# Relative-position attention: rows written in halves, and the row minimum of even units subtracted on VectorE

## The diff under test

Each write to `bd_rows` now takes one query block of two heads (2 x 128 rows of 513 values, each 2,052 bytes in a row) as soon as it is copied, so there are 128 writes of half the size. Two semaphores count four of them each in place of one a head. The extra product on TensorE and its constant are gone; VectorE subtracts an even unit's minimum in place, right after the `negate` of the odd unit behind it. On VectorE `norm` runs before the step's `negate`, not after it.

```diff
-        def rows(h):
-            return padded[h // 4 % 3, h % 4, :].rearrange("(p c) -> p c", c=QB * ROW)
+        def rows(n):
+            it, hp, r = pair_place(n)
+            return padded[it % 3, 2 * hp:2 * hp + 2, :].rearrange("h (p r j) -> p h r j", r=QB, j=ROW)[:, :, r, :]
...
-                def write(h):
-                    last = h // 2 * QB + QB - 1
-                    if last < EARLY:
-                        sp.wait_ge(s_row, last // 2 + 1)
-                        sp.wait_ge(s_row_early, last // 2 + 1)
+                def write(n):
+                    it, hp, r = pair_place(n)
+                    if n < EARLY:
+                        sp.wait_ge(s_row_early if n % 2 else s_row, n // 2 + 1)
                     else:
-                        sp.wait_ge(s_row, last + 1 - EARLY // 2)
-                        if last - QB < EARLY:
-                            sp.wait_ge(s_row_early, EARLY // 2)
-                    sp.dma_start(rows(h), staged[:, h % 4, :, :].rearrange("p r j -> p (r j)")
-                                 ).then_inc(w_land[h % 4], 16)
+                        sp.wait_ge(s_row, n + 1 - EARLY // 2)
+                    sp.dma_start(rows(n), staged[:, 2 * hp:2 * hp + 2, r, :]).then_inc(w_land[hp], 16)
...
                 def read(h):
-                    act.wait_ge(w_land[h % 4], 16 * (h // 4 + 1))
+                    act.wait_ge(w_land[h % 4 // 2], 16 * QB * (h // 4 + 1))
...
+                def shift(n):
+                    v.wait_ge(s_neg, n + 1)
+                    v.tensor_scalar(neg[:, n % NEGS, :], neg[:, n % NEGS, :], nmax[:, n % NEGS:n % NEGS + 1], None,
+                                    ALU.subtract).then_inc(s_sub_even, 1)
...
                 for s in range(N + 4 + LAG + 4):
+                    if s >= 10 and s % 4 == 2 and (s - 10) // 4 < HEADS:
+                        norm((s - 10) // 4)
                     if s < N:
                         negate(s)
+                        if s % 2:
+                            shift(s - 1)
...
-                    if s >= 10 and s % 4 == 2 and (s - 10) // 4 < HEADS:
-                        norm((s - 10) // 4)
...
                 def turn(n):
-                    if n % 2:
-                        pe.wait_ge(s_sub, n // 2 + 1)
-                    else:
-                        pe.wait_ge(s_neg, n + 1)
-                        pe.wait_ge(neg_eye, 1)
+                    pe.wait_ge(s_sub if n % 2 else s_sub_even, n // 2 + 1)
                     if n >= 2:
                         pe.wait_ge(s_exp, n - 1)
                     for j in range(QB):
-                        last = pe.matmul(psT[n % 2][:, j * P:(j + 1) * P], neg[:, n % NEGS, j * P:(j + 1) * P],
-                                         ident[:], start=j == 0, stop=n % 2 == 1 and j == QB - 1, is_transpose=True)
-                    if n % 2 == 0:
-                        last = pe.matmul(psT[n % 2].rearrange("k (j q) -> k j q", j=QB),
-                                         nmax[:, n % NEGS:n % NEGS + 1].to_broadcast([P, P]),
-                                         minus[:].rearrange("k (a q) -> k a q", a=1).to_broadcast([P, QB, P]),
-                                         start=False, stop=True)
+                        last = pe.transpose(psT[n % 2][:, j * P:(j + 1) * P], neg[:, n % NEGS, j * P:(j + 1) * P],
+                                            ident[:])
                     last.then_inc(s_tr, 1)
```

More of the change, by code:

```diff
@@ L243, in self_attention @@
         neg = sb("neg", [P, NEGS, S])
-        nmax = sb("nmax", [P, NEGS], F32R)
+        nmax = sb("nmax", [P, NEGS])
         probT = sb("probT", [P, 2, 4, QB, P])
@@ L248, in self_attention @@
         rinv = sb("rinv", [P, 2, 4])
-        minus = sb("minus_ident", [P, P], F32R)
         psA = [psum[:, k, :] for k in range(2)]
@@ L262, in self_attention @@
         s_row_early = sem("s_d_rows_early")
-        w_land = [sem(f"s_rows_written{k}") for k in range(4)]
+        w_land = [sem(f"s_rows_written{k}") for k in range(2)]
         r_land = [sem(f"s_bd_read{k}") for k in range(RING)]
@@ L277, in self_attention @@
         zeroed = sem("s_zeroed")
-        neg_eye = sem("s_minus_ident")
+        s_sub_even = sem("s_shifted_even")
         s_kz = sem("s_key_band")
@@ L315, in _ @@
             def _(sp):
-                def write(h):
-                    last = h // 2 * QB + QB - 1
-                    if last < EARLY:
-                        sp.wait_ge(s_row, last // 2 + 1)
-                        sp.wait_ge(s_row_early, last // 2 + 1)
-                    else:
-                        sp.wait_ge(s_row, last + 1 - EARLY // 2)
-                        if last - QB < EARLY:
-                            sp.wait_ge(s_row_early, EARLY // 2)
-                    sp.dma_start(rows(h), staged[:, h % 4, :, :].rearrange("p r j -> p (r j)")
-                                 ).then_inc(w_land[h % 4], 16)
-                for h in range(HEADS):
-                    write(h)
-                    if h == 7:
+                def write(n):
+                    it, hp, r = pair_place(n)
+                    if n < EARLY:
+                        sp.wait_ge(s_row_early if n % 2 else s_row, n // 2 + 1)
+                    else:
+                        sp.wait_ge(s_row, n + 1 - EARLY // 2)
+                    sp.dma_start(rows(n), staged[:, 2 * hp:2 * hp + 2, r, :]).then_inc(w_land[hp], 16)
+                for n in range(N // 2):
+                    write(n)
+                    if n == 15:
                         for dst, src in ((c["wf"][:], t["wf"]), (c["bf"][:], t["bf"].to_broadcast([P, D])),
@@ L354, in shift @@
                     pool.tensor_scalar(neg[:, n % NEGS, :], neg[:, n % NEGS, :],
-                                       nmax[:, n % NEGS:n % NEGS + 1].bitcast(F32), None,
+                                       nmax[:, n % NEGS:n % NEGS + 1], None,
                                        ALU.subtract).then_inc(s_sub, 1)
@@ L367, in _ @@
                 pool.memset(ksz[:].bitcast(F32), 0.0).then_inc(kz_zero, 1)
-                pool.tensor_scalar(minus[:], ident[:], -1.0, None, ALU.mult).then_inc(neg_eye, 1)
                 pool.memset(vz[:], 0.0).then_inc(zeroed, 1)
@@ L372, in _ @@
                 pool.wait_ge(kz_zero, 1)
-                pool.wait_ge(neg_eye, 1)
                 pool.wait_ge(zeroed, 2)
@@ L405, in row_pair @@
                     if r == 0 and it:
-                        act.wait_ge(w_land[2 * hp], 16 * it)
-                        act.wait_ge(w_land[2 * hp + 1], 16 * it)
+                        act.wait_ge(w_land[hp], 16 * QB * it)
                     act.activation(staged[:, 2 * hp:2 * hp + 2, r, 1:ROW], psD, ACT.Copy).then_inc(s_row, 1)
@@ L468, in row_pair @@
                     if r == 1 and it:
-                        v.wait_ge(w_land[2 * hp], 16 * it)
-                        v.wait_ge(w_land[2 * hp + 1], 16 * it)
+                        v.wait_ge(w_land[hp], 16 * QB * it)
                     v.tensor_copy(staged[:, 2 * hp:2 * hp + 2, r, 1:ROW], bank).then_inc(s_row_early, 1)
```

## What the kernel has to compute

```python
q = (xn @ Wq + bq).reshape(b, s, H, HD)
k = (xn @ Wk + bk).reshape(b, s, H, HD)
val = (xn @ Wv + bv).reshape(b, s, H, HD)
p = (pe @ Wpos).reshape(s, H, HD)
AC = jnp.einsum('bihd,bjhd->bhij', q + u, k)
BD = jnp.einsum('bihd,jhd->bhij', q + v, p)
BD = _relative_shift(BD)      # a column of zeros in front, reshaped to (s+1, s), first row dropped
attn = jax.nn.softmax((AC + BD) / math.sqrt(d), axis=-1)
out = jnp.einsum('bhij,bjhd->bihd', attn, val).reshape(b, s, d)
```

## The kernel as it stood

| what | value |
|---|---|
| median of 3 runs | 835.08 us (831.39 to 838.88) |
| the profiled execution | 839.28 us, span 837.1 us |
| TensorE matmul busy | 725.8 us (87%) |
| VectorE, ScalarE, GpSimd busy | 550.0, 571.1, 329.9 us |
| the extra product (line 572) | 128 times, 61.3 us busy |
| `weigh` waits for the norm (line 497) | 23.0 us |
| GpSimd's subtraction (line 354) | 128 times, mean 1567 ns |
| VectorE adding two 128x512 tiles in SBUF (line 1278) | mean 719 ns |
| rows written | 64 transfers of 1026.0 KB, median 12.6 us to landing |
| rows read back | 64 transfers of 1024.0 KB, median 10.9 us to landing |

### One profiled run, no edit

The page is one execution under the profiler, slowest core; times in us unless marked ns, Lnnn a source line. Parts: engine busy times, 40 slices in busy tenths (PEclk is TensorE's granted clock), DMA queues, the critical chain, the costliest instruction groups (busy, mean ns, idle before and its releaser), DMA issues. The chain is left out here.

```text
span 837.1 us, 16643 instructions
## 1 busy us (share of the span) xinstructions
PE 725.8 (87%) x5868; PEld 535.2 (64%) x5868; DVE 550.0 (66%) x1359; ACT 571.1 (68%) x868; POOL 329.9 (39%) x351
## 2 busy tenths in 40 slices
PE   5439999899998999898988986699968999999993
PEld 3116666666666666665656863488866888888882
DVE  6416555555555555555555648888777888888877
ACT  4335677676676777666765434699847888888882
POOL 0305566555665556545656763122410221122200
PEclk9758999999999999999999997799978999999997
DMA  3499999999999999999999420000000000000001
GB/s 111 134 249 383 318 333 284 343 284 335 320 299 322 307 341 268 343 296 316 262 326 269 165 78 0 1 2 0 2 0 1 26 26 26 25 25 1 24 1 50
DMA packets 31057, 144.35 MB, mean 172 GB/s; under 512 B 4827, under 2 KB 12303, under 8 KB 14607
## 3 DMA queue, kind: packets, MB, share of 16 engines
q1 hardware_dynamic: 20671, 75.31, 29.3%
q10 hardware_dynamic: 10320, 68.16, 24.9%
HBM read 75.17 MB, written 68.29 MB: 171 GB/s over the span
## 5 line engine op out<-in xcount | busy, mean ns | idle before, releaser
L481 DVE CUSTOM_DVE_ANT_0 neg<-psum,bd 128x512 f32<-128x512 f32 x256 | 176.7, 690 | 187.6 <-PE psum L557 176.0
L354 POOL TENSOR_SCALAR neg<-neg,nmax 128x512 f32<-128x512 f32 x128 | 200.6, 1567 | 202.9 <-DVE nmax L481 202.9
L408 ACT ACTIVATE staged<-psum 128x1024 f32<-128x1024 f32 x121 | 124.3, 1027 | 103.9 <-PE psum L545 85.4
L415 ACT ACTIVATE probT<-psum 128x512 f32<-128x512 f32 x256 | 152.2, 595 | 48.9 <-PE psum L572 28.7
L569 PE MATMUL psum<-ident,neg 128*128 128x128 f32 x1024 | 154.2, 273 | 2.1 <-POOL neg L354 1.4
L569 PEld LDWEIGHTS psum<-ident,neg 128*128 128x128 f32 x1024 | 127.6, 141 | 32.6 <-issue 11.5
L557 PE MATMUL psum<-ksz,qus 128*128 128x512 f32 x256 | 141.0, 551 | 5.9 <-DVE nmax L481 5.9
L1251 DVE TENSOR_TENSOR hl<-hf,hh 128x512 fp32r<-128x512 f32 x128 | 93.0, 758 | 22.1 <-ACT hh L1207 22.0
L1203 ACT ACTIVATE hf<-psum,b 128x512 f32<-128x512 f32 x128 | 88.6, 692 | 22.7 <-PE psum L1346 13.5
L588 PE MATMUL psum<-probT,vz 128*32 128x128 f32 x2048 | 70.4, 275 | 33.0 <-DVE attn L497 23.0
L1207 ACT ACTIVATE hh<-psum,b 128x512 fp32r<-128x512 f32 x128 | 87.6, 685 | 0.0
(11 more groups left out here) (171 smaller groups left out, 1154.0 us busy)
## 6 DMA issues: line engine op xcount, KB each, us to landing
bd_rows<-staged SPq DMA_DIRECT2D x64, 1026.0 KB, 12.6
bd<-bd_rows ACTq DMA_DIRECT2D x64, 1024.0 KB, 10.9
w<-in_w SPq DMA_DIRECT2D x16, 256.0 KB, 3.0
out<-final SPq DMA_DIRECT2D x4, 256.0 KB, 2.0
wst<-in_wst SPq DMA_DIRECT2D x1, 520.0 KB, 6.8
xr<-in_x ACTq DMA_DIRECT2D x2, 256.0 KB, 4.2
xr<-in_x SPq DMA_DIRECT2D x2, 256.0 KB, 4.0
pick<-in_pick SPq DMA_DIRECT2D x1, 512.0 KB, 3.8
```

What stands on the lines that cost most here:

```text
L354: pool.tensor_scalar(neg[:, n % NEGS, :], neg[:, n % NEGS, :], nmax[:, n % NEGS:n % NEGS + 1].bitcast(F32), None, ALU.subtract).then_inc(s ...
L408: act.activation(staged[:, 2 * hp:2 * hp + 2, r, 1:ROW], psD, ACT.Copy).then_inc(s_row, 1)
L415: act.activation(probT[:, blk % 2, n % 4, :, :], psT[n % 2].rearrange("p (j i) -> p j i", j=QB), ACT.Exp, scale=-1.0).then_inc(s_exp, 1)
L481: v.tensor_tensor_reduce(neg[:, n % NEGS, :], psA[n % 2], bd[:, h % RING, n % QB, :], -SCALE, HUGE, ALU.add, ALU.min, nmax[:, n % NEGS:n % ...
```

## A guess before measuring

TensorE and DMA were taken as almost level limits in the attention: -14 us plus 0 to 24 if DMA is a hard limit, -40 or better if not, weighed to 821 us; range 788 to 854 us.

## Timing with the edit

New time over old: 1.0854, so slower.

The changed kernel takes 906.92 us (904.29 to 911.14) against 836.74 us for the kernel before: a ratio of 1.0854, 95% interval 1.0783 to 1.0925. It is 70 us slower. The last `negate` starts at 549.7 us of the span where it started at 483.3 us, and what follows takes 354 us in both, so the whole loss lies in the attention. Ten of these 66 us have passed when the first `negate` starts, at 73.4 us against 63.2. Ratios leave out executions in a slower state, which medians count: of the kernel with the new computing and the old writes one execution took 1,129 us, its median is 813.8 us, and that of the other three 809.5 us.

A forecast was written before the change was run, and what follows sets the result against it.

The forecast's parts named there:

- the price of the writes: DMA writes in the attention: rows of 2,052 bytes instead of 8,208 cost 0 to 12% more, 0 to 24 us.
- the forecast's own sum of 420 us: DMA in the attention: 64 heads write and read back 131 MB, at 312 GB/s 420 us, about the attention's time.
- the forecast's way to the other side: Short unaligned rows slow the writes by 12%, DMA sets the pace: 850 us; slower by over 1% had chance 0.29.
- its own terms (835 - 14 + 24): Whole kernel, if DMA is a hard limit: -14 us plus 0 to 24 us for dearer writes.
- near both limits: Most of the attention: TensorE busy 182 of 200 us, DMA engines busy 0.98 at 312 GB/s, almost level.
- 2% more, 8 us: Attention before its last 20 us: idle DMA share allows a gain of only 2% of 400 us, 8 us.
- The 64 us of TensorE time: TensorE: 41 us from 128 extra products dropped, plus 23 us of waits for the norm that should mostly vanish.
- the bound of 0.72 us: VectorE: 128 added passes over SBUF of at most 0.72 us, 92 us, fitting since it is idle 44%.

## Looking back

### Why the prediction was wrong

The forecast was 821 us, with at most 854 us; it was 906.92 us.

**The main cause is how the written rows lie in HBM.** The change cuts each 8,208-byte row of a write into four of 2,052 bytes, so that only every fourth row starts on a multiple of 16 bytes, where each did before; such rows are called uneven here. With them the DMA engines moved 276 GB/s over 200 to 400 us at a busy share of 0.98, against 312 GB/s before. ScalarE waited 102 us for written rows to land before it could reuse their tile, and TensorE behind it. Two runs carry this. The new writes alone, on the computing of before, took 885.9 us, 6.1% more than the kernel before. And the whole change with rows of 2,064 bytes in place of 2,052 (which leaves out the shift, and changes nothing else in sizes or order) took 777.2 us: 130 us less (126 by the ratios) for 12 bytes more.

**The step that failed is the price of the writes.** The forecast said that they would cost 0 to 12% more, the DMA work 0 to 6%, 0 to 24 us. It took that from the weight loads late in the kernel, 57 ns per KB against 51 ns for the large writes, which it read as packets of about 1 KB. They were reads of 512 and 2,048 bytes on engines that were nearly idle (a share of 4.7%), so they could say nothing of uneven rows under load. Small rows as such indeed cost no time here: even rows of 2,048 bytes took 776.2 us and rows of 8,192 bytes 773.9 us. The typical packet was not mispriced either: the median 2,048-byte weight packet took 84 ns, and the median written row of 2,052 bytes 85 ns. What the forecast lacked is the slow packets: a tenth of the written rows took 212 ns or more, so the mean was 126 ns, against 90 ns with rows of 2,064 bytes. Measured, the writes' queue needed 61.8 us of an engine per MB, 22% above the 50.8 us of before, and the reads 4% more; as DMA work that is 13%, or 55 us in the forecast's own sum of 420 us, and the new writes alone cost 52.6 us. "Short unaligned rows" stood in the forecast's way to the other side, but with the same 12% and priced at 850 us, where its own terms (835 - 14 + 24) give 845.

**That the kernel stood near both limits was right, but the share was read too hard.** The forecast took the DMA share of 0.98 to allow 2% more, 8 us, "unless the busy share overstates". It does: with the old writes and the new computing a share of 0.99 went with 336 GB/s, and that kernel took 813.8 us, 19.6 us less than before and not 14.

**The 64 us of TensorE time were too many, but near as a sum without DMA.** With rows of 8,192 bytes (again without the shift) the old computing took 821.8 us and the new 773.9 us, some 52 us once each is set against the kernel before on its own chip. VectorE's extra pass took 0.54 us and not the bound of 0.72 us, and it fitted, as forecast. GpSimd's subtraction went from 1,567 to 1,679 ns, and no run shows what that costs by itself.

**The forecast added the two parts, and they don't add.** The computing gains 19.6 us with the old rows and costs 21 us with the new. Put on the new writes one step after another, the norm's earlier place gained 25 us (885.9 to 861.1), VectorE's pass, with TensorE still making a product of zeros, cost 4 us or nothing (865.5), and leaving out that product cost 41 us (906.9). In the run with the product ScalarE's stops for landing were 66.8 us and not 102.1, the clock was 0.93 and not 0.87 between 60 and 500 us, and DMA moved 294 GB/s and not 275. A lighter TensorE meeting a DMA limit thus lost more than it had saved. Whether the clock, the timing of reads against writes or something else leads is open. It isn't the breadth of the wait: with a semaphore for each small write in place of one for four, the time was 903.7 us. Nor do the steps add in every order: taken from the whole change, the norm's earlier place was worth nothing (904.6 us without it).

Also open: why rows of 2,052 bytes cost 47 us less when the heads are read back from their first byte (859.6 us), while that start makes no difference at 2,064 bytes (776.5 and 777.2 us); whether it is the start or the length of a row that must be even, since both were changed together; what holds up some packets and not others; and why rows of 8,208 bytes, a multiple of 16 as 2,064 is, went with longer landing times (12.6 us against 5.2 us with 8,192 bytes, where the heads were also read back from their first byte).

The Trainium skill, DMA: Bandwidth & Descriptors, section "How a descriptor splits into AXI transactions", says that a descriptor is cut at 256-byte boundaries and that one which starts off such a boundary pays for bytes that are fetched and not used. Taken for writes as well, which the page doesn't say, that rule would by our estimate make 2,064-byte rows, most of which start off a boundary, cost about as much as 2,052-byte rows; this case's runs don't agree, with 777.2 us against 906.9 us. The section "Why small descriptors are slow (HBM only)" puts a fixed overhead on each packet; with rows of 2,048 bytes against 8,192 the DMA share was 1.03 against 0.95 (200 to 300 us), which agrees, and the time differed by 2 us.

### What to carry to other kernels

Before a write to HBM is split, look at what its new rows start on and how long they are, not only at their size: rows of 2,048, 2,064 and 2,112 bytes (776 to 778 us) were as good as rows of 8,192 (773.9 us), and rows of 2,052 bytes took 906.9 us. A price taken from other transfers holds only for their direction, their starts and the load on the engines; look up what sizes their packets really had, and look at how they spread and not only at the mean. When two parts of a change meet the same limit, measure them apart and together; here a gain of 20 us turned into a loss of 21 us. The new computing with the old large writes, one head at a time, took 807.2 us, 3.5% less than the kernel before.

### What the runs showed of the hardware

- The busy share of the DMA engines stood at 0.98 to 1.01 with 276, 312, 336 and 359 GB/s, according to the rows and the demand. Landing times told more: 5.2 us for 1,024 KB in rows of 8,192 bytes (313 GB/s, share 0.82) and 12.6 us for 1,026 KB in rows of 8,208 (312 GB/s, share 0.98), with different starts of the reads.
- Uneven rows in HBM slow the mean and not the median: written packets of 2,052 bytes took 85 ns in the median and 126 ns in the mean, those of 2,064 bytes 85 and 90 ns.
- The side of HBM mattered most: with the SBUF rows on 64-byte multiples the changed kernel took 900.0 us, with the HBM rows on 2,048-byte multiples (and the heads read from their first byte) 778.1 us.
- Work of no use made the kernel faster: 128 products with zeros took the changed kernel from 906.9 to 865.5 us; why is open.
- With TensorE in stops behind ScalarE, such as the one of 292.8 to 298.2 us, its granted clock went to the lower of its levels of 1.2 and 2.4 GHz and back, with a mean of 0.89 over 200 us; where TensorE was busy for 197.55 of 200 us it was 1.00.
